# Quantised attention in steps of four heads: a new order of TensorE's work, extra constant products, 32-row score operands, and the operand copy on ScalarE

**Profiler page.** The page is one execution under the profiler, slowest core; times in us unless marked ns, Lnnn a source line. Parts: engine busy times, 40 slices in busy tenths (PEclk is TensorE's granted clock), DMA queues, the critical chain, the costliest instruction groups (busy, mean ns, idle before and its releaser), DMA issues.

```text
span 715.1 us, 13153 instructions
## 1 busy us (share of the span) xinstructions
PE 583.7 (82%) x4796; PEld 338.3 (47%) x4796; DVE 506.4 (71%) x946; ACT 471.2 (66%) x1150; POOL 262.0 (37%) x345
## 2 busy tenths in 40 slices
PE   7569997577698998898787878877789889677985
PEld 3322224145345665566553434333567553356763
DVE  6786243965789888987788677179974659985563
ACT  5448997766286887786255556467677649668752
POOL 6013004401188997786355324000354200045400
PEclk9879998889955555557699988799799999989998
DMA  8600000000000000000000000000000000000001
GB/s 304 196 1 1 1 1 2 0 0 1 0 1 2 1 1 1 1 2 2 0 2 1 2 1 1 1 1 0 1 2 4 1 0 0 1 3 2 2 1 30
DMA packets 9347, 10.27 MB, mean 14 GB/s; under 512 B 2906, under 2 KB 8004, under 8 KB 9156
## 3 DMA queue, kind: packets, MB, share of 16 engines
q1 hardware_dynamic: 9284, 9.43, 4.0%
HBM read 8.91 MB, written 0.52 MB: 13 GB/s over the span
## 4 chain that ended last, share of the span: by engine, by line
PE 44%; DVE 37%; ACT 10%; issue 6%; POOL 1%; DMA 1%; DVEq 0%; ACTq 0%; POOLq 0%
PE ps L1819 6%; PE ps L1652 4%; PE ps L1806 3%; PE ps L2002 3%; ACT arena L697 3%; DVE s_nmB L1276 3%; PE ps L1723 3%; DVE s_dss L1442 2%; PE ps L1695 2%; PE ps L1949 2%; DVE s_nmD L1552 2%; PE ps L2281 2%; PE ps L2271 2%; DVE arena L1470 2%; DVE staged L1468 2%
## 5 line engine op out<-in xcount | busy, mean ns | idle before, releaser
L491 POOL TENSOR_SCALAR arena<-arena,s_rB,s_zpu 128x512 uint8<-128x512 f32 x128 | 113.6, 926 | 33.3 <-DVE s_rB L1210 33.1
L735 ACT ACTIVATE arena<-ps,s_nmB 128x512 f32<-128x512 f32 x128 | 86.6, 683 | 31.2 <-DVE s_nmB L1276 30.7
L1276 DVE TENSOR_REDUCE s_nmB<-ps 128x2 f32<-128x1024 f32 x64 | 77.4, 1218 | 9.2 <-PE ps L1806 9.0
L1658 PE MATMUL ps<-ones 128*128 128x512 f16 x164 | 49.3, 455 | 20.8 <-ACT s_rn L688 3.6
L697 ACT ACTIVATE arena<-ps 128x1024 f32<-128x1024 f32 x64 | 60.9, 1026 | 6.5 <-PE ps L1707 6.5
L1819 PE MATMUL ps<-cst,arena 128*128 128x128 f32 x256 | 60.8, 417 | 0.3 <-ACT arena L727 0.3
L1346 DVE TENSOR_REDUCE s_nmx<-ps 128x2 f32<-128x1024 f32 (+1 forms) x64 | 49.6, 819 | 11.8 <-PE ps L1928 11.3
L1819 PEld LDWEIGHTS ps<-cst,arena 128*128 128x128 f32 x256 | 48.9, 218 | 14.1 <-issue 7.2
L1806 PE MATMUL ps<-staged 8*128 8x512 f16 x128 | 44.4, 591 | 9.7 <-ACT arena L735 8.9
L562 POOL COPY arena<-arena 64x512 f32<-64x512 f32 x16 | 11.6, 723 | 95.9 <-PE ps L2147 93.7
L1552 DVE TENSOR_REDUCE s_nmD<-ps 128x4 f32<-128x512 f32 x32 | 22.1, 690 | 30.8 <-PE ps L2185 28.2
(11 more groups left out here) (375 smaller groups left out, 1530.9 us busy)
## 6 DMA issues: line engine op xcount, KB each, us to landing
w_d<-in_wqkv SPq DMA_DIRECT2D x2, 768.0 KB
vec<-in_vec SPq DMA_DIRECT2D x1, 1200.0 KB, 10.3
vec<-in_vec SPq DMA_DIRECT2D x1, 960.0 KB, 8.3
w_h<-in_w SPq DMA_DIRECT2D x2, 341.0 KB
x_tok<-in_x SPq DMA_DIRECT2D x1, 512.0 KB, 4.0
arena<-in_w_f SPq DMA_DIRECT2D x2, 256.0 KB, 7.8
rope<-in_rope SPq DMA_DIRECT2D x1, 512.0 KB, 9.0
w_do<-in_wo SPq DMA_DIRECT2D x2, 256.0 KB
```

The costliest lines, as they stand in the source:

```text
L491: nc.gpsimd.tensor_scalar(u8[:, n % 4, j // 2, :, 2 * (j % 2)], prob[:, n % 2, j * 512:j * 512 + 512], sm("rB", 8)[:, c:c + 1], sm("zpu", ...
L735: nc.scalar.activation(prob[:, n % 2, j * 512:j * 512 + 512], ps[:, j, :], ACT.Exp, bias=sm("nmB", 8)[:, c:c + 1], accum_out=sm("sumB", 8) ...
L1276: free(V.tensor_reduce(sm("nmB", 8)[:, c:c + 2], ps[:, 2 * half:2 * half + 2, :], X, ALU.max, negate=True), "maxB")
L1658: M(ps[:, 5, :], ones16[:, :], ones16[:, 0:1].to_broadcast([P, 512]), start=True, stop=True)
```

**Timings so far.**

| quantity | value |
|---|---|
| median of 3 runs | 718.24 us (716.78 to 719.41) |
| profiled execution | 716.8 us, its span 715.1 us |
| TensorE (PE) busy | 583.7 us, 82% |
| VectorE (DVE) busy | 506.4 us, 71% |
| ScalarE (ACT) busy | 471.2 us, 66% |
| GpSimd (POOL) busy | 262.0 us, 37% |
| mean granted TensorE clock | 0.831 |

**Reference program.**

```python
q = quant_act(q, q_alpha, q_zp, 4) * SCALE
k = quant_act(k, k_alpha, k_zp, 4)
v = quant_act(v, v_alpha, v_zp, 4)
attn = jnp.einsum('bhnd,bhmd->bhnm', q, k)
attn = jax.nn.softmax(attn, axis=-1)
attn = quant_act(attn, attn_alpha, attn_zp, 8)
out = jnp.einsum('bhnm,bhmd->bhnd', attn, v)
```

**Modification.** ScalarE takes over the copy of the operands for all groups but the first. VectorE's copy of the transposed codes moves to the head of a step and a step later. Scores contract 32 rows of `staged` instead of 8 (the other 24 are zero padding). The two halves of a step's transposes are split by the score products of heads 2 and 3. In all but the last six steps, TensorE does constant 128x128 products in two places of a step, whose results nobody reads: two of 512 columns each time, or nine of 112 columns while bank 7 holds transposed operands.

```diff
 # ScalarE, after exponential j of step n
+                    if j == 1 and n % TB == 2 and n // TB + 1 < B * 4:
+                        act.wait_ge(sem["tB"], n // TB + 2)
+                        nc.scalar.activation(staged[:, (n // TB + 1) % 2, :], ps16[:, 7, 0:1024], ACT.Copy)\
+                            .then_inc(sem["stagedB"], 1)
 # VectorE
             for n in range(B * H + 3):
                 if n < B * H:
+                    if n >= 4:
+                        codes_half(n - 4)
                     for half in range(2):
...
                         if half == 0 and n >= 1:
                             rates(n - 1)
-                        if half == 0 and n >= 3:
-                            codes_half(n - 3)
...
-                    if n % TB == 2 and n // TB + 1 < B * 4:
-                        stage_b(n // TB + 1)
                 if n == B * H:
                     rates(n - 1)
+                    codes_half(n - 4)
 # TensorE
-                    r = slice(32 * j, 32 * j + 2 * HQ)
+                    r = slice(32 * j, 32 * j + 32)
...
-            def pt_b(m):
-
-                for i in range(2):
+            def busy_b(n, second):
+
+                if n >= B * H - 6:
+                    return
+                if n % TB == 2 or (n % TB == 1 and second):
+                    for _ in range(9):
+                        M(ps[:, 6, 400:512], ones16[:, :], ones16[:, 0:1].to_broadcast([P, 112]), start=True, stop=True)
+                else:
+                    pe.wait_ge(sem["stagedB"], (n + 1) // TB + 1)
+                    for _ in range(2):
+                        M(ps[:, 7, :], ones16[:, :], ones16[:, 0:1].to_broadcast([P, 512]), start=True, stop=True)
+
+            def pt_b(m, halves):
+
+                for i in halves:
...
                 if n < B * H:
                     s_b(n, (0, 1))
                 if 3 <= n < B * H + 3:
-                    pt_b(n - 3)
+                    pt_b(n - 3, (0,))
+                busy_b(n, False)
                 if n < B * H:
                     s_b(n, (2, 3))
+                if 3 <= n < B * H + 3:
+                    pt_b(n - 3, (1,))
+                if n < B * H:
                     if n % TB == 1 and n // TB + 1 < B * 4:
...
                 if n >= 4:
                     pv_b(n - 4)
+                busy_b(n, True)
```

**Predicted.** It took TensorE's slowness at clock 0.50 to bound the quantised attention. Steps falling from 4.13 to 3.75 us give 32 x 0.38 = 12 us less; minus 1 us for the end, 11 us less: 707 us, range 699 to 717.

**Effect.** The kernel now needs 0.54% more time.

The changed kernel takes 721.83 us (median of 14 runs, 716.83 to 726.34) against 718.24 us (14 runs, 716.69 to 719.85): ratio 1.0054, 95% interval 1.0035 to 1.0072. It is 0.5% slower, and its runs spread over 9.5 us where those of before spread over 3.2 us. The profiled execution took 721.1 us, span 719.4 us, mean granted clock 0.877 instead of 0.831.

What follows compares the result with a forecast made beforehand.

Steps and rivals of the forecast that it cites:

- 12 us less in the steps: Quantised attention: 32 steps each 0.38 us shorter, from 4.13 to 3.75 us, before 1 us taken off for the end.
- the first step: Quantised attention: the full clock shortens a step from 4.13 to 3.75 us, 32 x 0.38 = 12 us less.
- the second: Quantised attention: constant products and 32-row scores bring the granted clock from 0.50 back to 1.00.
- A step takes 4.13 us because TensorE is slow: Quantised attention: 62 reductions in 128 us, two a step, give 4.13 us; TensorE busy 3.9 us of it at 0.50.
- At the full clock a step takes 3.75 us, set by GpSimd and VectorE: Quantised attention: TensorE falls to 2.9 us a step; GpSimd at 3.55 and VectorE at about 3.6 us then bind.
- TensorE's speed bounds the stage, and its slowness lengthens the waits: Quantised attention: no engine has slack; slow products add latency; reductions wait 8.5 us for scores, GpSimd 32 us for rates.
- the 11 us forecast: Whole kernel: 12 us less in the steps, minus 1 us for end steps without products, giving 707 us.
- Products and 32-row scores bring the clock to 1.00: Quantised attention: TensorE busy without pause with 128-row products regains clock 1.00, as constant products elsewhere go with clocks near 1.00.
- The products add 1.7 us a step at the low clock and half of that at the full one: Quantised attention, TensorE: constant products add about 1.7 us a step at the 455 ns mean, about half at full clock.
- The likeliest case: Quantised attention: clock returns to 1.00, a step takes 3.75 us, kernel 707 us; chance 0.80 for faster.
- The other side: Clock stays 0.50, TensorE 5.6 us a step with products; restored in a quarter of 26 steps, 745 us; slower 0.13.
- ScalarE can take the operand copy: Quantised attention: VectorE loses the operand copy, 4.8 us in all, which ScalarE can take.

**Why the prediction was wrong.**

The main cause of the slowdown is the constant products themselves. With them taken out and all the rest of the change kept, the kernel took 716.6 us instead of 721.8; the rest of the change against the kernel before (718.2 us) makes no difference that these runs resolve (ratio 0.9984, 0.9960 to 1.0007). Where the clock is still 0.50, most of the products' price is lost: there a step took 5.31 us with TensorE never idle, against 3.87 us before, with 1.72 us of products in it. Where the clock was at 1.00, a step took 3.74 us, a gain of only 0.13 us.

Two steps of the prediction failed: the size of the gain from a full clock, and the full clock itself. It forecast 12 us less in the steps, and they took 3.9 us more; by estimate the first step accounts for 8 of these 16 us and the second, with the price of the products at the low clock, for the rest. Step by step:

- *A step takes 4.13 us because TensorE is slow; the full clock takes 0.38 us off each of 32.* This failed. 4.13 us was a mean, 128 us over 31 steps, and it holds pauses: the four steps in which VectorE prepares the second batch took 19.26 us, and the eight around the first batch's output 18.38 and 17.70. An undisturbed four took 15.49, 3.87 a step. Against the 3.74 of the full clock the gain is 0.13 us a step, by estimate 4 us over 32 steps, not 12. That mean belonged in no comparison with an undisturbed 3.75.
- *At the full clock a step takes 3.75 us, set by GpSimd and VectorE.* The number held: 14.96 us for four steps at 1.00, with GpSimd busy 7.4 to 7.7 of 8 us. That TensorE stops limiting isn't shown there. It was forecast at 2.9 us a step but still busy 7.35 to 7.71 of 8 us, and its work stands in the chain of waits ahead of GpSimd's passes. With about a third of TensorE's work left out of the kernel before, GpSimd does set the step: it works 3.50 us of 3.77.
- *TensorE's speed bounds the stage, and its slowness lengthens the waits.* Half right. In the undisturbed steps of before TensorE was busy 8.00 of 8.00 us, but GpSimd's floor was only 0.1 us below. With that third of its work left out the kernel took 710.1 us instead of 718.2. Of the 10.7 us between the profiled executions 4.9 lie in the steps, which fits the 4 us above, and 3.9 ahead of them, in code that the cut leaves alone, so the whole 8 us isn't shown to be TensorE's speed. The same cut in the new order without products gave 714.4 us, only 3.9 below the kernel before, so the 11 us forecast was beyond what either order showed with TensorE relieved. And of the 32 us that GpSimd waited for rates, 15.0 were one wait, ahead of its first pass of the steps.
- *Products and 32-row scores bring the clock to 1.00.* This failed too, and turned a small gain into a loss. The clock was 0.81 from 210 to 260 us and 0.86 from 260 to 310, and 0.50 to 0.53 after 310, where there are no products. The fall at 222 us came where TensorE had waited for exponentials (0.45 and 0.21 us) and the one at 284 us behind a wait of 2.45 us for VectorE; products ran just ahead of both. Doubled, the products held the clock at 0.97 to 1.00, and the kernel took 724.7 us, because TensorE was then full at 2.4 GHz too, 4.13 us a step. So neither amount paid.
- *The products add 1.7 us a step at the low clock and half of that at the full one.* The size was right, in part by luck: the two pairs of a step took 0.87 + 0.85 us in the chain at 0.50, and 0.45 + 0.43 at 1.00. But the 455 ns that it came from is a mean of records that overlap and that stem from both clocks (376 to 634 ns, median 379). The likeliest case charged the products only at the full clock, taking the clock as all or nothing. The other side was named, at 5.6 us a step (measured 5.31), but only as an unlikely case at 745 us, while a clock held for part of the time was the case that came.
- *ScalarE can take the operand copy.* It takes 1.03 us there against 0.68 on VectorE. Its price wasn't isolated.

The spread of the times fits the main cause. Of the changed kernel's 14 runs, the three with a mean clock of 0.891 or more took 716.8 to 719.2 us, the four at 0.875 or less 722.6 to 726.3; between them the order is mixed. With the products doubled and the clock steady four runs agreed within 2.3 us.

What stays open is what the new order costs. By the median times, taking it on gained 1.4 us (unresolved) with TensorE's full work and lost 4.2 us with TensorE relieved. By the profiled executions it lengthened the steps both times, from 131.1 to 133.0 us and from 126.2 to 128.8, but both traces of the new order are of the slowest of ten runs. Which of ScalarE's copy and the moved VectorE copy that is wasn't tested, and the 1.6 us that the profiled execution of the changed kernel lost ahead of the steps stay unexplained.

**What to carry to other kernels.**

Work added to lift TensorE's clock is charged at the low clock before it pays at the high one, and again after every pause that lets the clock fall. Before adding it, compare one undisturbed period at the low clock with what the next engine allows: here 3.87 us against 3.74. With 0.13 us won in a step at the high clock and 1.44 lost in one at the low clock (5.31 against 3.87), the products would by estimate pay only if fewer than one step in twelve ran at the low clock. A mean over a stage, pauses included, isn't that period. And a run that leaves out part of the engine's work shows what its speed is worth without the price.

**What the runs showed of the hardware.**

- TensorE was busy 47.1 of 50 us at a clock of 0.50 before, and 8.00 of 8.00 us at 0.50 from 228 to 236 us in the changed kernel. The Trainium skill, TensorE: Matmul & The Clock Gate, section "Part 1: The HAM clock gate", says that the slow state is the default and that activity releases it. This case's traces agree in part: with the products doubled the clock was 0.97 to 1.00, but a TensorE busy without a pause in the record stayed at 0.50. They show two levels (a pair of 512-column products is either 0.85 to 0.87 or 0.43 to 0.45 us of the chain of waits), and the busy time in the record did not tell which of them was granted.
- Score products over 32 rows instead of 8, with the same 512 columns, went with mean clocks of 0.871 to 0.893 instead of 0.858 to 0.878 and with 721.8 instead of 730.1 us (14 runs and four) when the constant products were present. Without the constant products the clock was 0.53 (210 to 310 us) in spite of the 32 rows.
- Two executions of the changed kernel differed by up to 9.5 us on one core, those with a lower mean clock being mostly the slower ones; a single profile of such a kernel can mislead.
